# The order of the first transfers and of two weight sums in a perceiver layer

### Which function is being tuned?

```python
x = x + xattn(layernorm(x), k_cache=ctx, v_cache=ctx, wq, wk, wv, wo)   # ctx: 32 x 1601 x 256
x = x + attn(layernorm(x), W_q, W_dkv, W_uk, W_uv, W_o_w, W_o_b)
x = x + ffn(layernorm(x), w_gate, w_up, w_down)

def _quant_weight(w):
    scale = jnp.mean(jnp.abs(w)) + EPS
    wq = jnp.clip(jnp.round(w / scale), -1.0, 1.0)
    return (wq, scale)
...
gate = jax.nn.silu(_qlinear(x, w_gate))
up = _qlinear(x, w_up)
return _qlinear(gate * up, w_down)
```

### Which lines change?

SyncE issues x of pair 0 first, then the constants, wq and wk, and then both halves of the first context; x of pair 1, wv, gate and up follow. ScalarE does the exponentials of pair 0 before the two sums. Nothing else moves: the later transfers and the programs of TensorE, VectorE and GpSimd are the same.

```diff
-            load_ctx0(0); load_consts(0); load_wqk(0); load_x_ln(0)
-            load_gate_up(0); load_ctx1(0); load_x_ln(1); load_wv(0)
+            load_x_ln(0); load_consts(0); load_wqk(0); load_ctx0(0)
+            load_ctx1(0); load_x_ln(1); load_wv(0); load_gate_up(0)
             load_ctx0(1); load_ctx1(1); load_rows0(0); load_rows2(0)
...
-            copy_xn1_t(0); copy_k_t(0); copy_q_t(0); sum_abs_gate_up(0)
-            cross_exp(0); copy_xn1_t(1); copy_v(0); copy_q_t(1)
+            copy_xn1_t(0); copy_k_t(0); copy_q_t(0); cross_exp(0)
+            sum_abs_gate_up(0); copy_xn1_t(1); copy_v(0); copy_q_t(1)
             copy_k_t(1); copy_v(1); cross_exp(1); copy_xn1_t(2)
```

### What did one profiled run look like?

How to read it: one execution, slowest core, us unless ns; L and a number is a source line. 1 busy time by engine, 2 the same in 40 slices (tenths; PEclk the granted TensorE clock), 3 DMA queues, 4 the chain that set the end, 5 groups by cost and what they waited for, 6 DMA issues and landing times.

```text
span 478.8 us, 15018 instructions
## 1 busy us (share of the span) xinstructions
PE 430.0 (90%) x6308; PEld 276.9 (58%) x6308; DVE 314.3 (66%) x635; ACT 196.9 (41%) x475; POOL 192.2 (40%) x300
## 2 busy tenths in 40 slices
PE   0769999999999999999999999998999999987752
PEld 0444475746575674857575756566575757665421
DVE  0122456467787667777787775685767788888862
ACT  2432231515362443526262635344352636354532
POOL 1302165152725435444435273244714442745321
PEclk9979999999999999999999999999999999998887
DMA  8999999995479795959599899798594532100000
GB/s 319 402 400 356 361 388 343 400 339 177 178 282 383 245 353 190 345 197 363 205 355 370 300 374 305 294 304 316 165 356 132 188 124 90 35 14 1 25 0 22
DMA packets 49297, 119.63 MB, mean 250 GB/s; under 512 B 4560, under 2 KB 31696, under 8 KB 48848
## 3 DMA queue, kind: packets, MB, share of 16 engines
q1 hardware_dynamic: 49232, 118.69, 69.7%
HBM read 116.57 MB, written 2.10 MB: 248 GB/s over the span
## 4 chain that ended last, share of the span: by engine, by line
PE 85%; DVE 4%; issue 4%; ACT 2%; POOL 2%; DMA 2%; SPq 1%; POOLq 0%; DVEq 0%; ACTq 0%
PE PS L379 20%; PE PS L389 19%; PE PS L366 10%; PE PS L372 9%; PE PS L395 6%; PE PS L590 3%; PE PS L715 3%; PE PS L360 2%; PE PS L626 2%; PE PS L631 2%; DMA x_ln<-in_x 2%; PE PS L534 2%; PE PS L560 1%; PE PS L704 1%; PE PS L582 1%
## 5 line engine op out<-in xcount | busy, mean ns | idle before, releaser
L379 PE MATMUL PS<-ctx_t_sb,q_t 128*32 128x417 f32 x1024 | 95.9, 515 | 4.3 <-issue 3.1
L194 POOL TENSOR_TENSOR k_heads<-k_t,consts_sb 128x512 f32<-128x512 f32 x32 | 34.2, 1080 | 92.4 <-ACT k_t L1263 92.4
L1236 ACT ACTIVATE prob<-PS,minus_max 128x417 f32<-128x417 f32 x64 | 38.0, 608 | 74.0 <-DVE minus_max L873 74.0
L379 PEld LDWEIGHTS PS<-ctx_t_sb,q_t 128*32 128x32 f32 x1024 | 32.7, 109 | 57.6 <-issue 56.1
L389 PE MATMUL PS<-rows_sb,prob_t 128*64 128x256 f32 x512 | 60.6, 383 | 0.0
L1419 POOL TENSOR_SCALAR var_eps<-mean_var 128x1 f32<-128x1 f32 x48 | 10.6, 221 | 115.9 <-DVE mean_var L841 115.9
L389 PEld LDWEIGHTS PS<-rows_sb,prob_t 128*64 128x64 f32 x512 | 34.9, 137 | 19.2 <-issue 3.1
L1305 ACT ACTIVATE hidden<-hidden,numbers 128x1024 f32<-128x1024 f32 x16 | 18.4, 1148 | 57.8 <-DVE numbers L1047 57.8
L1424 POOL TENSOR_SCALAR xn<-x,mean_var,rstd 128x256 f32<-128x256 f32 x32 | 39.9, 1246 | 2.2
L845 DVE STREAM_TRANSPOSE prob_t<-prob 128x1024 f32<-128x1024 f32 (+1 forms) x32 | 32.9, 1034 | 3.6 <-ACT prob L1236 2.5
L972 DVE RECIPROCAL o_t<-PS 128x256 f32<-128x256 f32 x16 | 28.1, 1755 | 10.7 <-PE PS L631 10.1
(11 more groups left out here) (134 smaller groups left out, 895.8 us busy)
## 6 DMA issues: line engine op xcount, KB each, us to landing
rows_sb<-in_ctx_rows SPq DMA_DIRECT2D x64, 512.0 KB, 8.0
ctx_t_sb<-in_ctx_old SPq DMA_DIRECT2D x32, 834.0 KB, 9.0
ctx_t_sb<-in_ctx_new SPq DMA_DIRECT2D x32, 770.0 KB, 11.1
rows_end_sb<-in_ctx_rows SPq DMA_DIRECT2D x32, 512.0 KB, 6.1
x_ln<-in_x SPq DMA_DIRECT2D x16, 128.0 KB, 10.2
last_sb<-in_ctx_last SPq DMA_DIRECT2D x32, 64.0 KB, 8.9
mixed_sb<-in_ctx_tail SPq DMA_DIRECT2D x32, 64.0 KB, 6.0
x_res<-in_x SPq DMA_DIRECT2D x16, 128.0 KB, 7.5
```

What stands on the lines that cost most here:

```text
L194: return eng.tensor_tensor(dst, src.rearrange("p (b k) -> p b k", b=2).unsqueeze(2).to_broadcast([P, 2, GH, HALF]), head_rows.unsqueeze(1) ...
L379: mm = pe.matmul(bank(i)[quarter(g), 0:SLOTS], q_t[:, d, quarter(i)], ctx_t_sb[p % 2][b][:, g, d, :], start=(d == 0), stop=(d == DC - 1))
L1236: ins = act.activation(prob[:, i, 1:1 + SLOTS], bank(i)[:, 0:SLOTS], ACT.Exp, bias=minus_max[:, i:i + 1], scale=1.0 / D ** 0.5, accum_out= ...
```

### How fast was the old version?

| what | before |
|---|---|
| median of 3 runs | 481.89 us (481.75 to 482.86) |
| profiled execution | 481.17 us, span 478.8 us |
| TensorE busy | 430.0 us, 90% |
| VectorE, ScalarE, GpSimd busy | 314.3, 196.9, 192.2 us |
| granted TensorE clock, mean | 0.975 |
| bytes moved | 119.63 MB, mean 250 GB/s |

### What happened to the run time?

The edit saved 0.6% of the run time.

The changed kernel takes 479.70 us (median of 10 runs, 477.76 to 485.42) against 482.19 us (10 runs, 480.27 to 485.20) of the kernel before on the same chip: ratio 0.994, 95% interval 0.9916 to 0.9964. That is 2.9 us faster by the ratio and 2.5 us by the medians; 5.0 us had been forecast. The run of 485.42 us was a slow one and is left out of the ratio. The profiled execution took 479.63 us, its span is 477.2 us.

A forecast was written before the change was run, and what follows sets the result against it. TensorE was taken to bound the kernel nearly everywhere, with 90% of the span. A start 6.8 us earlier less 1.8 us for the sums gave 5.0 us net, so 476.9 us was forecast, between 475.2 and 479.4.

The forecast's parts named there:

- x first lets TensorE start earlier: At the kernel's start, x issued first lands at 3.6 to 4.5 us; TensorE starts at about 7.3, 6.8 us earlier.
- The start of the kernel before: At the head of the old queue, x lands at 10.99 us and TensorE begins at 14.13, the baseline for the gain.
- Both halves of the first context land before they are asked for: In pair 0's chain, the halves land at 11 and 14.6 us, needed at 12.4 and 15.4, so no wait.
- The sums give back 1.8 us: Before the copy of xn for pair 1, 3.9 us of sums replace a 2.1 us wait: 1.8 us more.
- the lower clock after a longer idle time: On TensorE, part of the strongest slower case, with late rows or context: lead lost, 484 us; slower given 0.03.
- The lead lasts, as later transfers have a few microseconds of slack: After pair 1's contexts, later transfers have a few microseconds of slack, so the lead should reach the end.
- The faster side: For the whole kernel, the outcome faster than before, given 0.92, against same 0.05 and slower 0.03.
- the net lead: Over the first two pairs, 6.8 us earlier start less 1.8 us for the sums: 5.0 us, kept to the end.

### Why was the prediction right in direction and too large in size?

**What happened.** The kernel got 2.9 us faster by the ratio 0.994 (0.9916 to 0.9964), since TensorE, which is busy nearly all the time from 36 us on and runs in a fixed order, gets to the scores of pair 1 some 2.6 us earlier. It starts 7.2 us earlier, because x no longer waits behind 2.3 MB, and 4.5 of these are given back before those scores: 2.1 up to the gathered maximum of pair 0, nearly all because the first context lands later than the chain now asks for it; 1.7 behind the two sums; and 0.8 at a lower TensorE clock. The means over the profiled executions of three kernels with the old start (before, and before with small transfers or stores moved elsewhere) and four with the new one (changed, and changed with the same moves) show it, in us:

| TensorE starts | old order | new order | lead |
|---|---|---|---|
| its first work | 13.20 | 6.03 | 7.2 |
| gathering the maximum of pair 0 | 25.64 | 20.55 | 5.1 |
| the keys of pair 1 | 31.20 | 27.78 | 3.4 |
| the scores of pair 1 | 35.51 | 32.87 | 2.6 |

The same means give a lead of 2.3 us where the kernel before is at 264 us, and 1.6 at the end; single profiles differ by more than that.

**x first lets TensorE start earlier: right, and underestimated.** The forecast was a start at 7.3; it came at 6.0, as x landed 2.2 us after its issue. The Trainium skill ("DMA: Bandwidth & Descriptors", section "Latency and other measured facts") speaks of a fixed cost of about 2 us for a transfer; this transfer of 128 KB into an empty queue agrees with that.

**The start of the kernel before: taken from an execution that was late.** The forecast took its gain from a start at 14.13 us in the one profile it had. Three other executions with the old order started at 12.62, 12.80 and 12.84, since x landed at 9.5 to 9.7 us instead of 11.0. One profile's landing was 1.3 to 1.5 us off the others', a quarter of the net gain that was forecast. The start that came 1.3 us earlier than forecast and this one nearly cancel, by luck: 6.8 us were forecast and 7.2 measured.

**Both halves of the first context land before they are asked for: this step failed.** They were expected at 11 and 14.6 us and needed at 12.4 and 15.4, so the forecast put this wait at nothing. In the four executions with the new order they landed at 11.2 to 12.5 and 15.4 to 16.7, and the chain came to the first at about 11.0. The changed kernel waited 0.85 us for the first half (0.39 more than for the copy that ended before it) and 1.21 for the second; with two later stores moved as well, the first half's scores began only at 12.62. From the start to the gathered maximum it takes 14.5 us in the mean instead of 12.4, 2.1 us of the lead. In two of the four the second half's scores began 0.7 and 0.4 us after their data and not 0.1 as in the other two, since slow products (887 ns for one of 128x417, against 516) held up the first half. By these rows most of the 2.1 us is the landing; no run separates the two.

The throughput explains a part: between 2 and 8.75 us the queue moved 291 to 306 GB/s with the new order and 351 to 369 with the old one. In the two profiles shown here that is 0.30 MB less, an estimated 0.75 us at the 400 GB/s that follow, of the 0.9 us by which the second half came late in the changed kernel. The forecast used the old order's throughput row for the new one. It also read sizes counted in 1024 bytes against a row counted in 1000 (4026 KB are 4.12 MB and not 4.0), which made the second half's landing about 0.2 us too early. The windows of the kernel before and of the changed one (stretch, its length, busy time of PE, PEld, DVE, ACT and POOL, granted clock, DMA share, GB/s):

```profile
2.00:8.75 6.75, 0.00 (x0) 0.00 (x0) 0.00 (x0) 0.20 (x1) 0.03 (x1) 1.00 0.96 351
```
```profile
2.00:8.75 6.75, 2.22 (x9) 1.82 (x10) 0.61 (x2) 1.49 (x5) 2.07 (x4) 1.00 0.94 306
```

Which of the small transfers at the queue's head slows it was not tried.

**The sums give back 1.8 us: right.** Between the gathered maximum and the keys of pair 1 there are 7.23 us in all four executions with the new order, and 5.21 to 5.73 with the old one, 1.7 us more in the mean. With the sums' place changed alone and the queue as before, the kernel took 484.52 us, ratio 1.0053 (1.002 to 1.0085), and had the same 7.23. With the queue's order changed alone it took 481.40 us, ratio 0.9975 (0.994 to 1.0009), as ScalarE then sat until the up weights landed at 22.0 us and did the exponentials only after the sums. So the sums' new place costs time under the old queue. Under the new one it saves 1.7 us by the medians, with intervals that overlap, and the keys of pair 1 start at 27.06 instead of 30.84. Neither half of the change is worth what both are.

**What the sum put at nothing: the clock ahead of the scores of pair 1.** The forecast named the lower clock after a longer idle time only as a way to come out slower. From the keys of pair 1 to its scores it takes 3.84 to 4.58 us with the old order and 4.48 to 5.54 with the new one, 0.8 us more in the mean, for the same products. The granted clock of that stretch is 0.62 to 0.75 with the old order and 0.50 to 0.63 with the new one, a mix of its two levels of 1.2 and 2.4 GHz. The windows of this stretch, in the kernel before, in the changed one, and in the changed one with three small transfers and two stores moved:

```profile
31.99:36.50 4.51, 4.51 (x28) 4.13 (x32) 0.00 (x0) 1.29 (x5) 0.00 (x0) 0.63 1.04 412
```
```profile
27.06:31.54 4.48, 4.48 (x28) 4.10 (x32) 0.00 (x0) 1.28 (x5) 0.00 (x0) 0.63 1.04 401
```
```profile
26.99:32.53 5.54, 5.54 (x28) 4.71 (x32) 0.00 (x0) 1.29 (x6) 0.00 (x0) 0.50 1.07 291
```

In the changed kernel's own profile this stretch costs nothing extra; the 0.8 us come from the other three. TensorE's idle time behind the sums, about 2 us more than before, is the likely cause, but it isn't shown: with the sums moved alone under the old queue TensorE waits as long, and the stretch takes 4.27 us at a clock of 0.67. With the queue's order changed alone it waits 6.7 us ahead of the product before, and the stretch takes 3.82 us at 0.75. The Trainium skill ("TensorE: Matmul & The Clock Gate", part 1, "What's actually happening") has idleness lower the clock to 1.2 GHz and activity release it. The rows agree: in the changed kernel's profile the granted clock is 0.50, the lower level, in 24 to 28 us, after two waits of 2.42 us, and 1.00 in 32 to 36 us, when TensorE has worked without a pause since 27.06.

**The lead lasts, as later transfers have a few microseconds of slack: half right.** In the changed kernel's profiled execution, whose lead was 4.96 us, the tails of the context (64 KB each) were waited for 1.30 and 0.81 us and the residual's x cost 0.5, and 2.5 us were left. With these three transfers moved ahead the waits went, but the kernel took 481.64 us, ratio 0.9963 (0.9925 to 1.0001), and was not faster. An execution of the changed kernel with two later stores moved had a lead of 2.84 us ahead of these places and lost only 0.25 there. So they are a ceiling on good starts and not the main cause. The forecast's slack of a few microseconds didn't hold for them.

**A store at 332 us: a cost of both kernels.** ScalarE may write an output tile only when the store before has read it. In one execution this store's late landing, with the next store and a lower clock after it, took 5.9 us of lead. With two stores moved ahead, the kernel before took 480.19 us, ratio 0.9969 (0.9943 to 0.9995), and the changed one 479.21 us, ratio 0.9959 (0.9937 to 0.998). So it isn't what separates the forecast from the result. It stays open how much of the lead the stores let through from run to run: with them moved, the two kernels are 1.0 us apart by medians, and the intervals overlap.

**The range.** 475.2 to 479.4 us was given around 476.9. The ratio 0.994 on the 481.89 us of before is 479.0, at its upper end; the median of the runs, 479.70, lies just above it. The faster side, with 0.92, was right. The term that was most mis-sized is the net lead: 5.0 us forecast, 2.6 measured at the scores of pair 1, for the contexts' 2.1 and the clock's 0.8, which the sum both had at nothing.

### What carries over to other kernels?

When a transfer is moved to the head of a queue, follow the chain to the next transfer that it now reaches earlier: here 2.1 of 7.2 us were lost up to the very next one, and the throughput of the old order was no guide to the new one. Put a one-off piece of work on another engine where the bounding engine is busy: the two sums cost nothing under the scores, and 1.7 us in a stretch where TensorE waits for the same engine. Take the start of a kernel from several executions, as a landing moves by more than a microsecond between them. Test a change of order and of place together as well as apart, since each alone can be worth little or be a loss.

### What was unexpected in the hardware?

- The landing of the same transfer in the same order differs between executions: x at 9.5, 9.7 and 11.0 us.
- With the queue full, SyncE's issue itself takes long, whatever the transfer: the pair at 13.37 us took 8.01 us for two of 512 KB in the changed kernel, and the pair at 14.18 took 7.70 us for two of 64 KB when the tails stood there.
- Between 2 and 8.75 us the queue ran at 269 to 306 GB/s with the small transfers first, and at 351 to 369 GB/s with a half of the context first.
- The granted clock that the profile lists reads 1.00 in the first 20 us, yet products there take what they take later at 0.50 (2.07 and 2.08 us for eight), up to about 16.4 us in some executions and 11 in another.
